# Graph attention of a perceiver block: squares on ScalarE, spread placings, and a gather cut in two

## The chip, the cores and the metric

The kernel runs on one core of a Trainium2 chip. The metric is the device time of one execution in microseconds (us), the median of several runs. A core has five engines that work side by side, each through its own instructions in order: PE (TensorE, matmuls; PEld is its weight load), DVE (VectorE), ACT (ScalarE), POOL (GpSimd) and SP (SyncE, which here only issues DMAs). They wait for each other on semaphores. TensorE's clock has two levels in the profile, 1.2 and 2.4 GHz; "PEclk" is the share granted.

## The reference, cut to what matters

The whole is a two-layer perceiver block. The change touches its first part alone, a graph attention over 16 latent rows (`LAT`) of 512 points with 32 channels, in two layers:

```python
gf = concat([center, neigh - center])          # per sorting method, 4 methods, 10 neighbours
x16 = allf[..., perm].reshape(B * N, k, total).astype(float16).astype(float32)
scores = einsum('bihd,bjhd->bhij', qh, qh) / sqrt(headdim)
out = einsum('bhij,bjhd->bihd', softmax(scores), qh)
h1 = einsum('oc,bnkc->bonk', W_conv1, out @ W_lin.T + b_lin)      # 32 channels; 64 in layer two
mu = h.mean(axis=(2, 3)); var = h.var(axis=(2, 3))                # over all points and neighbours
h = lrelu((h - mu) / sqrt(var + 1e-05)); feats = h.max(axis=-1)
```

The neighbours come from a sort of the points by four keys (argsort of Morton and Hilbert keys). Layer two does the same with the result of layer one and 64 output channels.

## The kernel before

The stage in question is `graph_rows`. It is a hardware loop of 4 iterations; each handles 4 latent rows (`NS`) as 8 passes `r`: passes 0 to 3 are the first layer of the four rows, passes 4 to 7 their second layer. `layer(r)` is 0 or 1. Here "first-layer pass" and "second-layer pass" are these. A pass is cut into 6 batches `k` = 0 to 5 (`NB`), five of 8 units of three points and one of 3 units. Step number `step` = 6 r + k, and each engine walks through the steps on its own, in an order that is written out by hand in its block. There are 48 steps and 6 more to drain, so about 54 per iteration.

In a step the work is a software pipeline over three batches. PE: `scores(step)` and `values(step)`, then `attention(step - 2)`. DVE: `shift(step)` (row maxima of the scores, line 1000, 1003, 1004), `keep_outputs(step - 2)` (line 1031 takes the attention's result out of PSUM into `h`, line 1041 `bn_stats` on it, line 1042 the maximum over neighbours), `turn_weights(step - 1)` (line 1022, a transpose of the placed weights), `normalise(step)` (lines 1011 to 1013). ACT: `put_in_place(step - 1)` (line 757, needs `normalise`; DVE's transpose waits for it), Exp of the step (line 787, needs `shift`), then `take_over(step + 1)`: `keep_values` (line 742; 2 copies in a first-layer batch, 4 in a second-layer one, through two PSUM banks, so that PE's third and fourth piece of values wait for ACT's first and second copy), and by k more: k = 2 `keep_raw(r + 1)` (lines 720 to 724, waits for PE's gather), k = 3 `keep_sorted(r + 1)` (lines 730, 733, waits for PE's swap). All of `take_over(step + 1)` stands ahead of `put_in_place(step)` on ACT.

For the next pass, PE does `gather(r + 1)` at k = 2 (line 811, 48 matmuls with the permutation matrices `perm`, then 8 of line 820, four matmuls in two parts) and `swap(r + 1)` at k = 3 (line 829); its input `parts` is made by DVE's `split(r + 1)` at k = 0. `centre_term(r)` (line 852) is at k = 0. In first-layer passes PE also compares sort keys for the next iteration (`compare`, line 462, 16 units in 4, 6 and 6 at k = 1, 4, 5), ACT turns each into a rank (`take_sign`, line 749), and two PSUM banks are shared, so that PE's third unit waits for ACT's first. In second-layer passes DVE turns the ranks of the same row into `perm` (`place`, line 470, 16 instructions of 128x512 in a pass, three a step, one at k = 5). The statistics of a finished pass are combined at k = 1 (`moments`, line 1048), averaged over partitions by PE at k = 3 and 4 (`average`, line 912), for which DVE waits in `deviations` (line 1057) and `variance` (line 1066), and applied at k = 4.

Ahead of the loop `first_ranks` computes the ranks for the first iteration and places all 64 of them.

## Time and profile before

| what | us |
|---|---|
| median of 3 runs | 3989.61 (3987.14 to 3995.76) |
| the profiled execution: its own time | 3984.25 |
| the span of its trace | 3982.5 |
| graph loop, first transpose to last | 262.18 to 1965.90 |
| one iteration of it (the second) | 696.84 to 1133.77 |
| its drain and the start of the next | 1089.56 to 1133.77 |

A profile page gives the busy time of each engine, busy tenths in 40 slices, DMA queues, the chain that ended last, and the costliest groups of instructions. The trace behind it answers more closely: groups of instructions in a stretch, busy time of each engine by window, who waited for whom, and instructions in order of time. In a row `[idle before <-releaser]` is how long the engine stood idle ahead of the instruction and whose work ended that.

### The profile page before, as it was taken

To read this page: it belongs to the slowest core of one execution; us is meant where nothing else is said; L and a number is where in the kernel's file an instruction comes from. 1 tells how busy PE (TensorE), PEld (TensorE's weight loads), DVE (VectorE), ACT (ScalarE), POOL (GpSimd) and SP (SyncE) were. 2 spreads that over 40 slices of the span, in tenths; PEclk is the share of its full clock that TensorE was granted. 3 is DMA by queue.
4 is the path that set the end of the run, shared out by engine and by line. 5 is a ranking of instruction groups with operands and counts; after the bars stand their busy time and mean duration, and the time that the engine had idled before them with its cause. 6 is when DMAs were issued, how large, how long until landed. Compare 5 with 4: busy or idle time off the path is not lost. (4 is left out here: it accounts for less than half of the span.)

```text
span 3982.5 us, 95292 instructions
## 1 busy us (share of the span) xinstructions
PE 3052.6 (77%) x39624; PEld 1865.5 (47%) x39816; DVE 2589.6 (65%) x5009; ACT 1824.9 (46%) x3573; POOL 946.4 (24%) x1370
## 2 busy tenths in 40 slices
PE   0178785887768775887659979988989989998656
PEld 0135564455644564556433345545545544554242
DVE  6568896789958896889737545545555655651252
ACT  0056543664346543654212256656656656661110
POOL 1023331333133222333104032322223222320000
PEclk9987887778877887778779989989989989998856
DMA  0111110111111111111012110000000000001100
GB/s 22 33 27 42 35 31 23 44 39 32 24 38 41 32 34 25 43 35 34 27 33 97 36 34 13 13 23 13 13 14 13 24 2 24 13 13 64 32 0 28
DMA packets 63836, 115.66 MB, mean 29 GB/s; under 512 B 21179, under 2 KB 25023, under 8 KB 59590
## 3 DMA queue, kind: packets, MB, share of 16 engines
q1 hardware_dynamic: 63366, 109.17, 9.8%
q8 instruction: 323, 5.29, 0.6%
q14 instruction: 147, 1.20, 0.1%
HBM read 51.53 MB, written 6.13 MB: 14 GB/s over the span
## 5 line engine op out<-in xcount | busy, mean ns | idle before, releaser
L682 POOL TENSOR_TENSOR a_x<-a_sorted,a_centre 128x240 f16<-128x240 f32 (+1 forms) x768 | 432.3, 594 | 983.7 <-PE ps L885 870.9
L1861 DVE RECIPROCAL at_R<-at_R 128x512 f32<-128x512 f32 x128 | 429.2, 3353 | 318.1 <-ACT at_R L1815 318.1
L742 ACT COPY a_values<-ps 128x512 f32<-128x512 f32 (+2 forms) x528 | 286.0, 577 | 312.3 <-PE ps L885 311.1
L1700 POOL TENSOR_SCALAR at_pr<-at_pr,at_sum 128x544 f32<-128x544 f32 x128 | 210.5, 1645 | 915.8 <-DVE at_sum L1883 915.8
L902 PE MATMUL ps<-a_fullT,a_values 128*32 128x32 f32 (+1 forms) x11008 | 300.5, 230 | 113.8 <-DVE a_fullT L1022 105.1
L885 PE MATMUL ps<-a_wnei,a_x 128*32 128x128 f16 (+1 forms) x11008 | 344.5, 282 | 25.5 <-ACT a_values L742 16.2
L902 PEld LDWEIGHTS ps<-a_fullT,a_values 128*32 128x32 f32 (+1 forms) x11008 | 277.8, 145 | 173.6 <-DVE a_fullT L1022 121.2
L868 PE MATMUL ps<-a_apart,a_x 128*32 128x128 f16 x5504 | 168.7, 254 | 236.1 <-DVE a_e L1000 104.4
L757 ACT ACTIVATE a_full<-a_e,g_own 128x320 f32<-128x320 f32 (+1 forms) x576 | 266.0, 529 | 130.2 <-DVE a_e L1013 130.2
L885 PEld LDWEIGHTS ps<-a_wnei,a_x 128*32 128x32 f16 x11008 | 253.5, 113 | 79.6 <-ACT a_values L742 45.3
L1000 DVE TENSOR_REDUCE a_e<-ps 128x160 f32<-128x480 f32 (+1 forms) x352 | 211.7, 636 | 76.9 <-PE ps L868 76.0
L1022 DVE STREAM_TRANSPOSE a_fullT<-a_full 128x1024 f32<-128x1024 f32 x192 | 217.8, 1134 | 13.2 <-ACT a_full L757 6.7
L1800 ACT ACTIVATE at_pr<-at_pr,at_mx 128x544 f32<-128x544 f32 x128 | 95.7, 748 | 270.1 <-DVE at_mx L1870 270.0
L462 PE MATMUL ps<-a_rk 4*128 4x512 bf16 (+1 forms) x512 | 191.8, 505 | 12.7 <-ACT ps L749 12.6
L1031 DVE SCALAR_TENSOR_TENSOR a_h<-ps,a_scale,a_cterm 128x240 f32<-128x240 f32 (+1 forms) x288 | 126.5, 439 | 114.1 <-PE ps L902 106.2
L1777 PE MATMUL ps<-at_PT,at_V 128*128 128x128 f32 x1280 | 178.4, 290 | 20.6 <-issue 18.2
L1777 PEld LDWEIGHTS ps<-at_PT,at_V 128*128 128x128 f32 x1280 | 164.8, 204 | 31.2 <-issue 29.7
L1738 PE MATMUL ps<-at_sq,ca_mean 128*128 128x512 f32 x256 | 139.8, 629 | 48.6 <-issue 48.6
L868 PEld LDWEIGHTS ps<-a_apart,a_x 128*32 128x32 f16 x5504 | 94.5, 107 | 168.9 <-issue 106.7
L787 ACT ACTIVATE a_e<-a_e 128x320 f32<-128x320 f32 x192 | 83.9, 437 | 185.4 <-DVE a_e L1004 185.2
L749 ACT ACTIVATE ps<-ps 128x512 f32<-128x512 f32 x256 | 149.7, 585 | 37.8 <-PE ps L462 34.5
L1800 ACT ACT_TABLE_LOAD x128 | 164.2, 1283 | 2.3
(438 smaller groups left out, 6582.4 us busy)
## 6 DMA issues: line engine op xcount, KB each, us to landing
a_apart<-a_x SPq DMA_DIRECT2D x768, 64.0 KB, 2.0
g_xn<-in_ctxT SPq DMA_DIRECT2D x17, 1024.0 KB, 4.9
pl_wq<-in_wq SPq DMA_DIRECT2D x8, 1024.0 KB, 5.8
po_wo<-in_wo SPq DMA_DIRECT2D x8, 1024.0 KB, 4.8
e_wb<-in_e_wb SPq DMA_DIRECT2D x2, 1024.0 KB
ca_wk<-in_wk SPq DMA_DIRECT2D x1, 2048.0 KB, 13.8
ca_wv<-in_wv SPq DMA_DIRECT2D x1, 2048.0 KB, 18.0
scratch_v_lat<-pl_vout SPq DMA_DIRECT2D x8, 256.0 KB, 2.0
```

The costliest lines, as they stand in the source:

```text
L682: ins = pool.tensor_tensor(custom(x16, HD * U_MAX * h, [[HD, nu], [KNN, 3], [1, KNN]]), custom(window, F_COLS * h + at, [[3, nu], [1, 3], ...
L742: act.copy(w.values[:, q % 3, us[0] * cols:(us[-1] + 1) * cols], g.ps[:, 4 + i % 2, 0:len(us) * cols]).then_inc(s.vkept, 1)
L757: ins = act.mul(custom(w.full[:, :], KNN * a, [[HD, slots(q)], [1, KNN]]), w.e[:, q % 2, 0:slots(q), :], g.own[:, a:a + 1])
L868: ins = pe.matmul(g.ps[HD * h:HD * (h + 1), bank, at:at + P], w.x16[:, q % 2, h, u, :], custom(w.apart[:, q % 2], (h * U_MAX + u) * HD, [[ ...
L885: ins = pe.matmul(g.ps[HD * h:HD * (h + 1), 4 + i % 2, at:at + cols], w.x16[:, q % 2, h, u, :], w.wnei[l][:, part, h, :], start=(part == 0 ...
L902: ins = pe.matmul(g.ps[row:row + o, 6, at:at + HD], w.values[:, q % 3, slot * o:(slot + 1) * o], w.fullT[:, q % 2, HD * slot:HD * (slot + ...
L1000: dve.tensor_reduce(w.e[:, q % 2, a:b, :], custom(g.ps[:, bank, :], 0, [[HD, b - a], [1, KNN], [KNN, 3]]), AX.X, ALU.max).then_inc(s.packe ...
L1022: dve.transpose(w.fullT[:, q % 2, 0:HD * slots(q)], w.full[:, 0:HD * slots(q)]).then_inc(s.attn, 1)
L1700: pool.tensor_scalar(t.pr[:, j % 2, :], t.pr[:, j % 2, :], t.sum[:, j % 2, 1:2], None, ALU.mult).then_inc(s.prob, 1)
L1777: ins = pe.matmul(g.ps[:, 7, 0:P], t.V[:, n, h * P:(h + 1) * P], t.PT[:, j % 2, n, :], start=(n == 0), stop=(n == NB))
L1800: act.activation(t.pr[:, j % 2, :], t.pr[:, j % 2, :], ACT.Exp, bias=t.mx[:, j % 2, 1:2], scale=ATT_SCALE, accum_out=t.sum[:, j % 2, 0:1]) ...
L1861: link(dve.reciprocal(t.R[:, j % 2, :], t.R[:, j % 2, :]))
```

## The change

1. Statistics of second-layer passes: DVE's `bn_stats` (two a batch) and the two `bn_aggr` go. The extraction from PSUM (`scalar_tensor_tensor`) also accumulates the sum (`accum_out`), the last batch takes it by a `tensor_reduce`, and batch 0 gives a pivot (minus its mean). ACT does two `Square` activations a batch about the pivot with `accum_out` (new function `square`, between Exp and `take_over`), waiting for `held` from DVE. `moments` becomes six small DVE instructions and stands behind the placings. DVE waits for `squared` before it overwrites `h`. First-layer passes keep `bn_stats`.
2. Placings: rows 2 and 3 are placed in passes 0 and 1 of the next iteration (16 each), rows 0 and 1 in passes 4 to 7 (8 each pass). `first_ranks` places only the first two rows.
3. PE: `attention(step - 2)` stands ahead of `centre_term`, `gather` and `swap`. The gather is cut: 24 of its 48 matmuls at k = 1 (`gather_early`), the rest and the copies at k = 2. The four compares of k = 1 move to k = 0, still ahead of the attention, and so do their signs on ACT.
4. SP loads the rank tables at k = 3 instead of 5.

```diff
+GATHER_EARLY = 6
...
-    rank_at = {1: range(0, 4), 4: range(4, 10), 5: range(10, UNITS)}
+    rank_at = {0: range(0, 4), 4: range(4, 10), 5: range(10, UNITS)}
...
+    def places(r, k):
+        if r < 2:
+            return [(2 + r, i) for i in range(3 * k, 3 * k + 3 if k < NB - 1 else UNITS)]
+        if layer(r):
+            x, half = divmod(r - NS, 2)
+            return [(x, UNITS // 2 * half + i) for i in (range(2 * k, 2 * k + 2) if k < 2 else (k + 2,))]
+        return []
...
-                if k == NB - 1 and r + 1 < NS:
+                if k == 3 and r + 1 < NS:
                     load_ranks(r + 1)
...
+            def square(q):
+                if not 0 <= q < NQ or not layer(q // NB):
+                    return
+                r, k = divmod(q, NB)
+                act.wait_ge(s.held, held(q) + 1)
+                for half in range(2):
+                    h = w.h[:, half, 0:valid(k)]
+                    if half:
+                        act.wait_ge(s.squared, 2 * held(q) + 1)
+                    act.activation(w.squares[:, 0:valid(k)], h, ACT.Square, bias=w.pivot[:, r % 2, half:half + 1],
+                                   accum_out=w.sums[:, r % 2, half, 1, k:k + 1]).then_inc(s.squared, 1)
...
-                    if k == 0:
-                        centre_term(r)
                     if not layer(r):
                         for i in rank_at.get(k, ()):
                             compare(r, i)
+                attention(step - 2)
+                if step < NQ:
+                    if k == 0:
+                        centre_term(r)
+                    if k == 1:
+                        gather_early(r + 1)
                     if k == 2:
-                        gather(r + 1)
+                        gather_late(r + 1)
                     if k == 3:
                         swap(r + 1)
-                attention(step - 2)
...
-                    link(dve.bn_stats(w.stats[:, r % 2, half, k, :], w.h[:, half, 0:n]))
+                    if not l:
+                        link(dve.bn_stats(w.stats[:, r % 2, k, :], w.h[:, half, 0:valid(k)]))
...
+                    dve.wait_ge(s.squared, 2 * held((r + 1) * NB))
+                    link(dve.tensor_reduce(w.total[:, :, :], w.sums[:, r % 2], AX.X, ALU.add))
...
-                    for i in places(k):
+                    for x, i in places(r, k):
                         place(dve, g, w, s, x, i)
+                if done is not None and k == 1:
+                    moments(done)
```

How the order changes on PE, steps k = 1 and 2 of a second-layer pass (a_apart is the scores' operand, a_wnei the values', a_fullT the attention's, a_perm the gather's). Before:

```order
L885 MATMUL ps<-a_wnei,a_x 32x256 x64
L902 MATMUL ps<-a_fullT,a_values 64x32 x12
L861 MATMUL ps<-g_mask,g_identb 128x512
L868 MATMUL ps<-a_apart,a_x 32x128 x16
L861 MATMUL ps<-g_mask,g_identb 128x512
L868 MATMUL ps<-a_apart,a_x 32x128 x16
L885 MATMUL ps<-a_wnei,a_x 32x256 x64
L811 MATMUL ps<-a_perm,a_parts 32x512 x48
L820 MATMUL ps<-a_feat,g_copies 128x128 x4
L902 MATMUL ps<-a_fullT,a_values 64x32 x32
```

The same place in the change:

```order
L925 MATMUL ps<-a_wnei,a_x 32x256 x64
L942 MATMUL ps<-a_fullT,a_values 64x32 x12
L834 MATMUL ps<-a_perm,a_parts 32x512 x24
L901 MATMUL ps<-g_mask,g_identb 128x512
L908 MATMUL ps<-a_apart,a_x 32x128 x16
L901 MATMUL ps<-g_mask,g_identb 128x512
L908 MATMUL ps<-a_apart,a_x 32x128 x16
L925 MATMUL ps<-a_wnei,a_x 32x256 x64
L942 MATMUL ps<-a_fullT,a_values 64x32 x32
L834 MATMUL ps<-a_perm,a_parts 32x512 x24
L860 MATMUL ps<-a_feat,g_copies 128x128 x4
```

Half the gather now stands a step earlier, and the attention stands ahead of the other half.

On ACT, from the Exp of batch 1 to the Exp of batch 3 of such a pass, in the change (L736 to L740 is `keep_raw`, L746 and L749 `keep_sorted`, L775 `put_in_place`, L788 the squares):

```order
L817 ACTIVATE a_e<-a_e 128x320 [waits graph_shifted]
L788 ACTIVATE a_squares,a_sums<-a_h,a_pivot 128x80 [waits graph_held]
L788 ACTIVATE a_squares,a_sums<-a_h,a_pivot 128x80 [waits graph_squared]
L758 COPY a_values<-ps 128x512 [waits graph_mixed,graph_valued] x4
L736 COPY a_raw<-ps 128x512 [waits graph_gathered]
L737 COPY a_raw<-ps 128x4
L740 COPY a_centre<-ps 128x4x128 [waits graph_centred]
L775 ACTIVATE a_full<-a_e,g_own 128x32x10 [waits graph_attn,graph_normed]
L775 ACTIVATE a_full<-a_e,g_own 128x32x10 x2
L817 ACTIVATE a_e<-a_e 128x320 [waits graph_shifted]
L788 ACTIVATE a_squares,a_sums<-a_h,a_pivot 128x240 [waits graph_held]
L788 ACTIVATE a_squares,a_sums<-a_h,a_pivot 128x240 [waits graph_squared]
```

Before, the same rows stand without the L788 ones, in the same order; nothing else moved on ACT here.

On PE at the end of a first-layer pass and k = 0 of the next (a_rk are the compares, a_centre the centre term). Before:

```order
L868 MATMUL ps<-a_apart,a_x 32x128 x16
L885 MATMUL ps<-a_wnei,a_x 32x128 x64
L852 MATMUL ps<-a_centre,a_wcen 128x129 x12
L902 MATMUL ps<-a_fullT,a_values 32x32 x32
L861 MATMUL ps<-g_mask,g_identb 128x512
```

The same place in the change:

```order
L908 MATMUL ps<-a_apart,a_x 32x128 x16
L925 MATMUL ps<-a_wnei,a_x 32x128 x64
L464 MATMUL ps<-a_rk 128x512 x8
L942 MATMUL ps<-a_fullT,a_values 32x32 x32
L892 MATMUL ps<-a_centre,a_wcen 128x129 x12
L901 MATMUL ps<-g_mask,g_identb 128x512
```

The eight matmuls of four compares have come ahead of the attention of batch 4, and the centre term behind it.

## Rows read from the trace of the kernel before

**Rows 1.** Windows: busy PE, PEld, DVE, ACT, POOL, PEclk; passes 1 and 5, second iteration.

```profile
746.33:789.83 43.50, 37.37 (x994) 21.66 (x992) 37.38 (x83) 29.05 (x73) 15.62 (x31) 0.74 0.18 42
933.33:989.87 56.54, 44.09 (x1025) 34.25 (x1019) 52.35 (x122) 25.12 (x53) 16.80 (x32) 0.83 0.13 32
```

**Rows 2.** Instructions by form, DVE in pass 5: busy, mean ns, idle before.

```profile
L470 DVE TENSOR_SCALAR a_perm<-g_targets,a_rank 128x512 bf16<-128x512 f16 x16 | 5.8, 412 | 0.1
L1031 DVE SCALAR_TENSOR_TENSOR a_h<-ps,a_scale,a_cterm 128x240 f32<-128x240 f32 x10 | 4.7, 466 | 1.7 <-PE ps L902 1.4 <-DVE a_var L1066 0.2
L1041 DVE BATCH_NORM_STATS2 a_stats<-a_h 128x6 f32<-128x240 f32 x10 | 4.1, 410 | 0.3
```

**Rows 3.** Waits of DVE in the second iteration: total us, times, longest.

```profile
DVE a_h L1031 <- PE ps L902: 27.1, 17, 5.7
DVE a_var L1066 <- PE ps L912: 4.8, 5, 1.6
```

**Rows 4.** Instructions by form over the whole span, DVE's narrow form.

```profile
L1041 DVE BATCH_NORM_STATS2 a_stats<-a_h 128x6 f32<-128x80 f32 x48 | 11.7, 244 | 1.7
```

**Rows 5.** Instructions by form over the whole span: ACT.

```profile
L787 ACT ACTIVATE a_e<-a_e 128x320 f32<-128x320 f32 x160 | 74.5, 465 | 157.5 <-DVE a_e L1004 157.4
L749 ACT ACTIVATION_READ_ACCUMULATOR ps<-ps 128x1 f32 x256 | 49.5, 193 | 0.0
L1800 ACT ACT_TABLE_LOAD x128 | 164.2, 1283 | 2.3
L1809 ACT ACTIVATE at_sq<-ps 128x512 f32<-128x512 f32 x128 | 75.1, 587 | 0.0
```

**Rows 6.** Timeline of pass 5, k = 2 and 3: start us, us, engine, line.

```profile
991.27 2.76 PE L811 MATMUL ps<-a_perm,a_parts 128*32 128x512 bf16 x48
...
995.05 2.06 PE L902 MATMUL ps<-a_fullT,a_values 128*64 128x32 f32 x64
...
995.64 1.47 ACT L757 ACTIVATE a_full<-a_e,g_own 128x320 f32<-128x320 f32 x3
...
999.93 1.25 DVE L1022 STREAM_TRANSPOSE a_fullT<-a_full 128x1024 f32<-128x1024 f32 x1
...
1000.49 1.11 PE L829 MATMUL ps<-a_raw,g_pick 128*32 128x138 f32 x32
```

**Rows 7.** Timeline one and two batches later in the same pass.

```profile
1003.52 0.61 PE L912 MATMUL ps<-a_mv,g_avg 128*128 128x1 f32 x4
...
1005.34 0.15 DVE L1057 COPY a_mean<-ps 128x1 f32<-128x1 f32 x1
...
1018.61 3.63 PE L902 MATMUL ps<-a_fullT,a_values 128*64 128x32 f32 x64 [2.51 <-DVE a_fullT L1022]
```

**Rows 8.** Timeline of a first-layer pass, end of k = 0 and k = 1.

```profile
779.94 0.76 PE L902 MATMUL ps<-a_fullT,a_values 128*32 128x32 f32 x64
...
781.32 0.46 DVE L1031 SCALAR_TENSOR_TENSOR a_h<-ps,a_scale,a_cterm 128x240 f32<-128x240 f32 x1
...
782.85 1.04 PE L462 MATMUL ps<-a_rk 4*128 4x512 bf16 x4
...
785.38 0.40 PE L902 MATMUL ps<-a_fullT,a_values 128*32 128x32 f32 x24
```

**Rows 9.** Timeline, k = 2 of pass 0 of the third iteration.

```profile
1147.43 1.47 ACT L757 ACTIVATE a_full<-a_e,g_own 128x320 f32<-128x320 f32 x3
...
1147.69 0.47 DVE L1031 SCALAR_TENSOR_TENSOR a_h<-ps,a_scale,a_cterm 128x240 f32<-128x240 f32 x1 [5.48 <-PE ps L902]
...
1149.07 1.25 DVE L1022 STREAM_TRANSPOSE a_fullT<-a_full 128x1024 f32<-128x1024 f32 x1
```

**Rows 10.** Timeline, DVE in `first_ranks`: two turns of its cycle.

```profile
219.86 0.68 DVE L525 SCALAR_TENSOR_TENSOR a_values<-ps,a_values 128x512 bf16<-128x512 f32 x1
...
220.78 0.88 DVE L470 TENSOR_SCALAR a_perm<-g_targets,a_rank 128x512 bf16<-128x512 f16 x3
221.57 0.68 DVE L525 SCALAR_TENSOR_TENSOR a_values<-ps,a_values 128x512 bf16<-128x512 f32 x1
```

More of the change, by code:

```diff
@@ L566, in group @@
         return r // runs * NS + r % NS
-    def places(k):
-        return range(3 * k, 3 * k + 3 if k < NB - 1 else UNITS)
+    def places(r, k):
[5 more added lines that the diff above has]
+        return []
     def variances(r):
@@ L780, in _ @@
             take_over(0)
-            for step in range(NQ + 1):
-                if step >= 1:
+            for step in range(NQ + 2):
+                if 1 <= step <= NQ:
                     put_in_place(step - 1)
@@ L787, in _ @@
                     act.activation(flat(e), flat(e), ACT.Exp, scale=INV_SQRT_HD).then_inc(s.exped, 1)
+                square(step - 2)
                 take_over(step + 1)
@@ L797, in bank7, with gather_some, gather_early @@
                 writes[0] += 1
-            def gather(r):
-                x = r % NS
+            def gather_some(r, some):
+                for i in some:
+                    p, c = divmod(i, NCH)
+                    for m in range(METHODS):
+                        ins = pe.matmul(g.ps[C_IN * m:C_IN * (m + 1), 2, :], w.parts[:, p, c, :],
+                                        w.perm[:, r % NS, m, c, :], start=(i == 0), stop=(i == 3 * NCH - 1),
+                                        skip_group_check=True)
+                return ins
+            def gather_early(r):
                 pe.wait_ge(s.parts, made(r))
+                if r in (2, 3):
+                    pe.wait_ge(s.perm, UNITS * (r - 1))
                 if r == runs:
-                    pe.wait_ge(s.perm, UNITS)
+                    pe.wait_ge(s.perm, UNITS * 3)
                 if made(r) > 1:
@@ L933, in _ @@
             if first:
-                gather(0)
+                gather_early(0)
+                gather_late(0)
                 swap(0)
```

77 lines of the change are left out of this document (47 added, 30 removed).

## The prediction

> **What bounds the kernel now.** I read the page first: DVE is busy 65% and PE 77% of the span, an average over stages. The graph loop is 1704 us of it, so I read that by windows, one pass at a time. A second-layer pass lasts 56.5 us and DVE is busy for 52.4 of them, ACT for 25.1; a first-layer pass lasts 43.5 us with DVE busy 37.4 and PE 37.4 at a granted clock of 0.74 [rows 1]. The reader should see that ACT is nearly idle where DVE is full. The waits of DVE come next: in one iteration it stands 27.1 us for PE's attention and 4.8 us for PE's average [rows 3]; most of that lies in first-layer passes (in pass 5 only 1.7 us stand ahead of line 1031 [rows 2]). So second-layer passes are bound by DVE's own instructions, and every microsecond taken off DVE there shows until the next wait. First-layer passes swing between PE and DVE. The timeline then shows the chain that will be next: at k = 2 PE's gather ends at 994.0, its copies at 995.05, ACT places the weights from 995.64 to 997.11, and DVE comes to transpose them only at 999.93 [rows 6]: 2.8 us of slack. One step later the average ends at 1004.13 and DVE asks for it at 1005.34 [rows 7]: 1.2 us of slack.
>
> **Second-layer passes, what leaves DVE.** Ten wide `bn_stats` at 0.410 and two narrow at 0.244, with about 0.03 between instructions, are 5.0 us a pass [rows 2, 4]. Eight placings fewer at 0.412 + 0.03 are 3.5 us [rows 2]. The two `bn_aggr` go; their price lies between the narrow and the wide `bn_stats`, taken 0.3 each, 0.6 us. Together 9.1 us.
>
> **What comes to DVE.** Six small instructions for the moments: the trace has none of this form in this place; the nearest are the mean's copy, 0.15 [rows 7], and the narrow `bn_stats`, 0.24 [rows 4], so with handovers of 0.03 to 0.1 they are 1.1 to 2.0, taken 1.2. Pivot 0.2, the reduce of the last batch 0.3 (the bounds are again 0.15 and 0.41). Twelve accumulator reads: between nothing and 0.19, which ACT's take [rows 5]; DVE's line 525 accumulates too, and of its cycle of 1.71 only 0.15 is left beside its 0.68 and the placings' 0.88 [rows 10], so I take 0.05 each, 0.6, upper bound 2.3. Semaphore increments 0.2. Together 2.5 us (1.7 to 5.1). Net 6.6 us less for DVE in a pass.
>
> **What it costs elsewhere.** A batch gives ACT two squares of 240 values. Exp of 320 values is 0.465 and an accumulator read 0.193 [rows 5]; the second waits for the first, so a batch costs ACT 1.1 to 1.4, taken 1.3. ACT has 31 us idle in the pass, so the sum is nothing; the place is what counts. The squares stand ahead of `keep_values`, so PE's third and fourth piece of values come that much later, and behind them the attention, which now comes ahead of the gather and the swap.
> At k = 2 the end of placing moves from 997.1 by +0.9 (narrow squares), +2.06 (attention first [rows 6]) and -1.4 (half of the gather's 2.76 [rows 6] is a step earlier, in time in which PE waits) to 998.7. DVE arrives at 999.93 less the 0.4 that it waited, 0.55 + 0.89 for statistics and 0.45 for one placing, plus 1.1 for moments, pivot and reduce: 998.7. The 2.8 us of slack are gone, the stall 0 to 0.5.
> At k = 3 ACT does Exp at 998.7, wide squares to 1000.5, copies to 1002.9 (1.6 us later than before). Then PE attention 2.06 to 1004.3, swap 1.1, average 0.6 [rows 6, 7]: 1006.1. DVE asks 5.4 us after its transpose began [rows 6, 7], less 0.6 for two placings: 1003.5. Stall 2.3 to 2.6 where 1.2 was slack. At k = 4 the same chain (squares, copies, attention, average) ends some 0.4 after DVE. Stalls together 3.0 a pass, and 3.6 of the 6.6 us remain.
> Passes 5, 6 and 7 give 3.6 each, 11 us. Pass 4 has only four of the six batches to save on, but it loses a wait for the gather of at least the mean 1.6 us [rows 3], no squares stand in its k = 2, and its centre term leaves the attention's way: 5.5 us. The drain gives 1 (two batches of statistics, less the longer moments). Second-layer sum: -17.5 us an iteration.
>
> A rule speaks against this half of the change. The Trainium skill, page "ScalarE: Activation LUTs", section "Rules for kernel authors", says to leave multiplications and additions to VectorE, which is the faster engine per element. That compares engines in isolation; by that rule alone the squares would be a loss, here the trace shows the fast engine full and the slow one idle for more than half of the pass.
>
> **First-layer passes.** Passes 0 and 1 get 16 placings each, 16 x 0.44 = 7.1 us [rows 2]. Of these only what lies in steps without a wait shows. Waits for PE follow at k = 2, 4 and 5, where PE and ACT work through compares and DVE arrives early: they hide the placings of k = 1, 3 and 4. In pass 0 those of k = 0 and 1 are hidden too (DVE stands 5.5 us at k = 2 [rows 9]). That leaves 1.2 in pass 0 and 2.7 in pass 1.
> Compares at k = 0: four take PE from 782.85 to 785.38, 2.5 us, until the attention can run [rows 8]. At k = 1 nobody waited for that attention. At k = 0 DVE's `keep_outputs` started without a wait at 781.32, 0.6 us after the attention's end at 780.70 [rows 8]; with +2.5 and some -0.7 for the centre term, which now follows it, it ends 1.2 us too late, with the handover 1.4. Three passes (1, 2, 3) pay it: 4.2 us.
> The gather's wait at k = 2, one of the 17 that take 1.6 on average [rows 3], goes for DVE's `keep_outputs`, but not for the transpose: ACT's placing stands behind `keep_raw`, which waits for the gather. In pass 0 DVE waited until 1147.69, yet the placing ended only at 1147.43 + 1.47 = 1148.90 [rows 9]. The gather's end moves by -1.6 (half of it) and +0.8 (attention), so 0.8 can be won, and the early half delays the next scores by up to 1 us. I count -0.7 for pass 0 and -0.3 for the others.
> Sum: 1.2 + 2.7 + 4.2 - 0.7 - 0.9 = +6.5, with 0.5 for PE's steps that start later, +7 us an iteration.
>
> **Before the loop.** `first_ranks` runs in a cycle of 1.71 us for three units, of which three placings are 0.88 [rows 10]. For the second half of 64 units they go; PE and ACT then set the pace, and I take 1.3 instead of 1.7 for 11 cycles: -4.5 us (0 to -6.5).
>
> **Sum.** 4 x (-17.5 + 7) - 4.5 = -46.5 us. The profiled execution took 3984.25, outside its span of 3982.5 lie 1.8 us; it goes to 3937.8. It stands 5.4 below the median of the runs, so the median goes to 3943 us. SP's earlier table load costs nothing: the tables are needed three steps later.
>
> **Rivals.**
> *The new waits don't form.* For it: PE idles less in second-layer passes, where it now falls to 1.2 GHz after its waits (the attention takes 3.63 behind a 2.51 us wait [rows 7], 2.06 without [rows 6]). At the higher clock throughout, values and gather catch up and the stalls stay small. The price: 3.0 x 3 + 2 in the second layer and 2 in the first, 13 us an iteration, 52 in all: 3891 us. Against: ACT's squares are in the chain and do not get faster with PE.
> *Slower.* The place is steps k = 2 to 4 of second-layer passes. PE waits for ACT twice there by some 2 us (squares ahead of the copies). If the clock drops each time, attention takes 3.63 instead of 2.06 in three steps, 4.7 us a pass, all of it in the chain to the average. Sixteen passes: +75, so 4018 us. It decides from 2.9 us a pass on, two attentions of three. For it: the granted clock of 0.83 [rows 1] already means a third of the time at 1.2 GHz. Against: in the same steps before, the attention took 2.06 [rows 6].
> *It evens out.* The compares at k = 0 and the placings, which take 0.29 alone (three in 0.88 [rows 10]) and 0.41 on average [rows 2], and so more in the worst places, cost first-layer passes 7 + 5 us, and stalls are 1.5 us larger in the second layer: 4 x 11.5 = 46, so 3989 us.
> *A table switch.* ACT's Square might not share a table with Exp. Line 1800 (Exp) shows one load of 1.283 for each of its 128 runs, line 1809 (Square) none of its own [rows 5], so I expect none. If it did: 96 batches by 2.6, less 1.5 of slack each, +105, so 4048 us.
> The table of sets in the Trainium skill ("ScalarE: Activation LUTs", "Table sets: the hidden batching unit") does not name square beside exp; its rule, batch by set, would give that last case, and the row on line 1809 speaks against it.
>
> **How the numbers follow.** Forecast 0.52 (between 3915 and 3980), no new waits 0.20, evened out 0.12, slower 0.13, table switch 0.03. A measurement of this kernel tells about 0.2%, 8 us. Faster: 0.52 + 0.20 + 0.02 = 0.74; within: 0.09; slower: 0.17. The range reaches down to 3893, where nearly all of the no-wait case lies, and up to 3998, past the evened-out case: left out are the slower case, the switch, and a tail below.
>
> **What would show it.** In the profile of the changed kernel: `bn_stats` 144 instead of 288 times; squares 0.4 to 0.5 us each without table loads; second-layer passes of 51 to 53 us; new DVE waits at the mean's copy (k = 3, 2 us) and small ones at the variance (k = 4); ACT's placing as releaser of the transpose at k = 2; passes 2 and 3 up by 1, pass 1 by 4 us; a wait of 1 to 1.5 us for the attention at k = 0. Second-layer passes near 49 us would mean the first rival, a clock below 0.8 there the second, a wait at k = 0 that is missing that the compares are cheaper than I think. What would make it wrong most: the order on ACT, which I hold to be the new chain.

## The result, and the profile after

The changed kernel takes 3933.1 us (3930.9 to 3936.1) where the kernel before takes 3988.9 (3987.1 to 3995.8): ratio 0.9857, interval 0.984 to 0.9875, or 56 us less. 47 us had been forecast. Its profiled execution has a span of 3929.9 us, 52.6 less than before.

Windows of the second iteration, passes 1 and 5 (columns as in [rows 1]: length, busy PE, PEld, DVE, ACT, POOL, granted clock, DMA share, GB/s):

```profile
729.28:773.48 44.20, 35.06 (x962) 20.27 (x972) 40.94 (x96) 28.19 (x73) 15.31 (x31) 0.81 0.16 40
...
905.51:959.87 54.36, 41.99 (x1009) 32.91 (x1015) 47.79 (x119) 30.57 (x77) 16.34 (x32) 0.91 0.15 35
```

Against [rows 1], pass 5 is only 2.2 us shorter though DVE has 4.6 us less to do in it. Pass 1 is 0.7 longer here (0.3 shorter in the mean of four iterations) though DVE has 3.6 us more to do, and PE's clock there is 0.81 instead of 0.74. The waits of DVE in the same iteration, to be read beside [rows 3]:

```profile
DVE a_h L1078 <- PE ps L942: 10.4, 10, 1.9
DVE a_mean L1117 <- PE ps L952: 9.2, 5, 3.4
...
DVE a_var L1126 <- PE ps L952: 5.1, 5, 1.5
```

The wait for the attention fell from 27.1 to 10.4 us. A new one came at the mean: 9.2 us, of which 1.2 are in the drain and were there before, where 1.2 us of slack had been in pass 5 [rows 7]. The wait at the variance, 4.8 us before and 5.1 now, moved: before, it lay in the first-layer passes and the drain, now it lies in passes 2, 3, 5 and 7 and the drain.

These rows are of the second iteration, and the iterations differ. In the second and fourth, passes 5 and 6 wait 2.1 and 3.4 us at the mean and 1.1 and nothing at the variance. In the first and third they wait 0.3 us at the mean and 1.6 to 1.8 at the variance. Pass 5 takes 54.4 us in the one pair and 54.6 in the other.

Forms of DVE in pass 5 (busy, mean ns, idle before), beside [rows 2] and [rows 4]:

```profile
L1097 DVE TENSOR_REDUCE a_peak<-a_h 128x24 f32<-128x240 f32 x10 | 4.0, 403 | 1.0 <-DVE a_h L1078 0.6 <-DVE a_pivot L1091 0.2
L472 DVE TENSOR_SCALAR a_perm<-g_targets,a_rank 128x512 bf16<-128x512 f16 x8 | 3.3, 434 | 0.0
...
L1078 DVE DVE_READ_ACCUMULATOR a_h<-ps,a_scale,a_cterm 128x1 f32 x10 | 0.8, 83 | 0.0
...
L1107 DVE COPY a_mv<-a_total 128x2 f32<-128x2 f32 x1 | 0.5, 539 | 0.0
```

The loop pass by pass, from the starts of DVE's transposes (a pass is counted from its batch 0 to the next pass's batch 0), mean of the four iterations:

| part of an iteration, us | before | after | change | forecast |
|---|---|---|---|---|
| end of pass 7, drain, restart, first step of pass 0 | 58.4 | 58.4 | 0.0 | -1 |
| rest of pass 0 | 34.6 | 37.0 | +2.4 | +0.5 |
| pass 1 | 44.0 | 43.7 | -0.3 | +3.8 |
| passes 2 and 3 | 88.0 | 85.1 | -2.9 | +2.2 |
| pass 4 | 54.6 | 48.2 | -6.4 | -5.5 |
| passes 5 and 6 | 112.0 | 109.0 | -3.0 | -7.2 |
| first five steps of pass 7 | 44.3 | 43.0 | -1.3 | -3.6 |

The sum is -11.5 us an iteration where -10.5 was forecast. (The column sums to -10.8; the forecast also had +0.5 for PE's later steps in the first layer, and had rounded 10.8 for passes 5 to 7 up to 11.) But the first layer gave 0.8 us where 7 were to be lost, and the second 10.7, drain included, where 17.5 were to be won. Two errors of 8 and 7 us cancelled. The experiments had to find both.

### The profile page after: what moved, and what is told of

Read it like the earlier page. It is cut to its first block and busy times, and to the rows that moved or that the text cites. A ratio compares the mean times of both kernels' runs of the same rounds, so it can differ in the third digit from the quotient of the medians.

```text
span 3929.9 us, 95926 instructions
## 1 busy us (share of the span) xinstructions
PE 3014.2 (77%) x39624; PEld 1833.2 (47%) x39816; DVE 2543.2 (65%) x5041; ACT 1912.4 (49%) x3957; POOL 940.0 (24%) x1370
## 5 line engine op out<-in xcount | busy, mean ns | idle before, releaser
L925 PE MATMUL ps<-a_wnei,a_x 128*32 128x128 f16 (+1 forms) x11008 | 323.2, 272 | 92.8 <-ACT a_values L758 92.0
L925 PEld LDWEIGHTS ps<-a_wnei,a_x 128*32 128x32 f16 x11008 | 241.4, 108 | 137.1 <-ACT a_values L758 116.8
L775 ACT ACTIVATE a_full<-a_e,g_own 128x320 f32<-128x320 f32 (+1 forms) x576 | 266.4, 531 | 31.8 <-DVE a_e L1057 31.8
L908 PE MATMUL ps<-a_apart,a_x 128*32 128x128 f16 x5504 | 160.7, 244 | 139.5 <-DMA a_apart<-a_x 80.1
L1805 PE MATMUL ps<-at_kT,at_qb 128*128 128x512 f32 x256 | 141.5, 636 | 7.3 <-DVE at_pr L1925 6.7
```

The source lines that it names most:

```text
L775: ins = act.mul(custom(w.full[:, :], KNN * a, [[HD, slots(q)], [1, KNN]]), w.e[:, q % 2, 0:slots(q), :], g.own[:, a:a + 1])
L908: ins = pe.matmul(g.ps[HD * h:HD * (h + 1), bank, at:at + P], w.x16[:, q % 2, h, u, :], custom(w.apart[:, q % 2], (h * U_MAX + u) * HD, [[ ...
L925: ins = pe.matmul(g.ps[HD * h:HD * (h + 1), 4 + i % 2, at:at + cols], w.x16[:, q % 2, h, u, :], w.wnei[l][:, part, h, :], start=(part == 0 ...
```

## Experiments

Each kernel below is the changed one with one edit unless said otherwise. Ratios are to the kernel before on the same chip, with their intervals. The steps are counted as VectorE makes them: in step k it turns the weights of batch k - 1, so "from k = 1 to 2" is from its transpose of batch 0 to that of batch 1. Pass times in the text are means over the four iterations of one trace.

| kernel | us | ratio |
|---|---|---|
| changed | 3933.1 | 0.9857 (0.984 to 0.9875) |
| stats_back | 3931.5 | 0.9854 (0.9835 to 0.9873) |
| attention_last | 3969.4 | 0.9955 (0.9939 to 0.9972) |
| gather_whole | 3971.6 | 0.9953 (0.9936 to 0.997) |
| compares_k1 | 3927.3 | 0.9845 (0.9828 to 0.9862) |
| squares_behind | 3892.6 | 0.9757 (0.9741 to 0.9774) |
| gather_first_l2 | 3929.6 | 0.9853 (0.9836 to 0.9869) |
| placings_back | 3949.6 | 0.9894 (0.9875 to 0.9914) |
| both | 3881.2 | 0.9729 (0.9713 to 0.9745) |
| order_alone | 3971.9 | 0.9956 (0.9943 to 0.9968) |
| late_no_squares | 3930.7 | 0.9855 (0.9837 to 0.9873) |
| attention_first | 3953.6 | 0.9908 (0.9891 to 0.9924) |
| both_compares_k1 | 3876.7 | 0.9723 (0.9707 to 0.9739) |

### Squares taken out: the half of the change that gave nothing

```diff
-                square(step - 2)
...
-                    if not l:
-                        link(dve.bn_stats(w.stats[:, r % 2, k, :], w.h[:, half, 0:valid(k)]))
+                    link(dve.bn_stats(w.stats[:, r % 2, half, k, :], w.h[:, half, 0:valid(k)]))
```

> The changed kernel with the second layer's statistics by bn_stats and bn_aggr again: no squares on ScalarE, no accumulated sums, no pivot. Placings, order on PE and the gather stay as changed. Theory 1, by the sizes of the prediction: VectorE gets 5.6 us of statistics back a pass and loses 2.5 us of small work, and the stalls of 3.0 us go, so all in all no change, 3930 to 3940 us. Theory 2, by the trace of the changed kernel: beside 5.5 us of statistics the new small work measures 4.7 us (moments 1.8, pivot 0.3, accumulator reads and their gaps 1.2, last batch and waits 1.4), so the squares save VectorE only 0.8 us a pass, while the waits at the mean and the variance cost 3.3 us. Then this kernel is faster than the changed one by 2 to 2.5 us in three passes of four iterations, about 25 us: 3908 us, and the waits at the mean (k = 3) are gone. Rival: VectorE's work is all that counts, the waits only move: slower, 3945 us or more.

3931.5 us, no difference from the changed kernel: the time is that of theory 1. Theory 2 fell on its first number: DVE is busy for 50.5 us in pass 5, so the squares save it 2.7 us (0.5 of it are cheaper placings), not 0.8.

```profile
913.66:967.01 53.35, 43.77 (x1029) 34.29 (x1031) 50.53 (x114) 24.25 (x52) 16.81 (x32) 0.84 0.14 34
```

Yet this pass is 1.0 us shorter than with squares. The squares cost 1.0 us in pass 5 and 0.7 in pass 6 and gain 0.3 in the five steps of pass 7 and 4.3 in pass 4. With them the drain is 1.6 longer and the first step of pass 0 0.6 shorter. In the time of a run nothing is left that can be told from noise: in passes 5 and 6, which have squares in every step, what they take off DVE comes back as waits.

### Squares moved behind the copies: the chain

```diff
-                square(step - 2)
-                take_over(step + 1)
+                take_over(step + 1, step - 2)
...
                     keep_values(q, n)
+                square(sq)
```

> The changed kernel with ScalarE's two squares of a batch behind the copies of the values instead of ahead of them; all else as changed. Theory: in the changed kernel PE waits 2.1 us at k = 3 and 2.0 us at k = 4 for a copy that stands behind the squares, and its clock falls behind it (values 1.82 instead of 1.11 us, attention 2.86 instead of 2.06); the average, and with it VectorE, is late by that. With the copies first the waits of 2 to 3.4 us at the mean and 1.1 to 1.5 us at the variance go, about 3 us in passes 5 to 7, while the squares fit into ScalarE's wait of 2.8 us for the gather and of 3.3 us for the swap: 8 to 9 us an iteration, 3900 us. Rival: the squares stand ahead of the placing in any case, so ScalarE's chain from Exp to placing is as long as before and VectorE waits for the placing or for the squares themselves instead: 3925 to 3940 us.

3892.6 us, 40 us less than the changed kernel, with no instruction added or taken away. In the changed kernel the timeline of pass 5, k = 3, shows the chain (start us, us, engine, line, in brackets the wait before and who ended it):

```profile
914.41 0.49 ACT L788 ACTIVATE a_squares<-a_h,a_pivot 128x240 bf16<-128x240 f32 x1
914.81 0.19 ACT L788 ACTIVATION_READ_ACCUMULATOR a_squares<-a_h,a_pivot 128x1 f32 x1
915.03 0.49 ACT L788 ACTIVATE a_squares<-a_h,a_pivot 128x240 bf16<-128x240 f32 x1
915.43 0.19 ACT L788 ACTIVATION_READ_ACCUMULATOR a_squares<-a_h,a_pivot 128x1 f32 x1
915.52 1.05 ACT L758 COPY a_values<-ps 128x512 f32<-128x512 f32 x2
916.14 1.82 PE L925 MATMUL ps<-a_wnei,a_x 128*32 128x256 f16 x32 [2.11 <-ACT a_values L758]
917.89 2.86 PE L942 MATMUL ps<-a_fullT,a_values 128*64 128x32 f32 x64
920.68 1.15 PE L869 MATMUL ps<-a_raw,g_pick 128*32 128x138 f32 x32
921.75 0.61 PE L952 MATMUL ps<-a_mv,g_avg 128*128 128x1 f32 x4
922.40 0.16 DVE L1117 COPY a_mean<-ps 128x1 f32<-128x1 f32 x1 [2.08 <-PE ps L952]
```

The squares hold the first copy back by 1.1 us, PE waits 2.1 us for it, and behind that wait its values take 1.82 and its attention 2.86 us. The granted clock is at its lower level there: 0.50 in the window of the changed kernel from 916.30 on.

```profile
916.30:919.60 3.30, 3.30 (x64) 2.68 (x58) 3.20 (x8) 1.45 (x3) 1.26 (x4) 0.50 0.02 5
```

The clock does not fall behind every such wait. In the first iteration of the same trace PE waits as long at the same place, and the clock stays at 1.00 over the values and the attention; it falls 10 us later, in k = 4, and stays at 0.50 for 17 us:

```profile
493.54 1.11 PE L925 MATMUL ps<-a_wnei,a_x 128*32 128x256 f16 x32 [2.12 <-ACT a_values L758]
494.57 2.06 PE L942 MATMUL ps<-a_fullT,a_values 128*64 128x32 f32 x64
498.28 0.16 DVE L1117 COPY a_mean<-ps 128x1 f32<-128x1 f32 x1 [0.32 <-PE ps L952]
503.30:520.30 17.00, 15.05 (x200) 13.11 (x193) 13.50 (x35) 7.48 (x20) 6.79 (x15) 0.50 0.14 33
```

So PE's wait alone leaves VectorE 0.3 us of wait at the mean, and with the lower clock on top it is 2.1. The same place in the second iteration with the squares behind:

```profile
910.10 1.11 PE L926 MATMUL ps<-a_wnei,a_x 128*32 128x256 f16 x32 [0.79 <-ACT a_values L758]
...
911.75 0.50 ACT L788 ACTIVATE a_squares<-a_h,a_pivot 128x240 bf16<-128x240 f32 x1
911.75 2.06 PE L943 MATMUL ps<-a_fullT,a_values 128*64 128x32 f32 x64 [0.54 <-DVE a_fullT L1067]
...
914.82 0.61 PE L953 MATMUL ps<-a_mv,g_avg 128*128 128x1 f32 x4
...
915.46 0.16 DVE L1118 COPY a_mean<-ps 128x1 f32<-128x1 f32 x1
```

Values 1.11 and attention 2.06, DVE does not wait, and the squares run beside the attention. PE's waits for the copies in one iteration, before the change, in the changed kernel and in this one (total us, times, longest):

```profile
PE ps L885 <- ACT a_values L742: 4.1, 16, 0.3
```

```profile
PE ps L925 <- ACT a_values L758: 23.4, 18, 2.2
```

```profile
PE ps L926 <- ACT a_values L758: 9.9, 19, 1.1
```

Passes 5, 6 and the five steps of 7 are shorter by 2.7, 2.8 and 4.5 us, and pass 5 is so by 2.5 us in the iteration whose clock had fallen at k = 3 and by 2.7 in the first, where it had not. None of these passes has a wait at the mean or the variance left. The rival (ScalarE's chain is as long in any case) fell.

### PE's order undone

```diff
-                attention(step - 2)
-                if step < NQ:
                     if k == 0:
                         centre_term(r)
...
                         swap(r + 1)
+                attention(step - 2)
```

The attention now stands behind centre term, compares, gather and swap, and the compares behind the centre term.

> The changed kernel with PE's attention behind centre term, compares, gather and swap, as before the change; the gather stays cut in two and the compares at k = 0. Theory 1, by the prediction: the wait for the gather's second half at k = 2 shows only in part, since the placing on ScalarE stands behind the gather anyway: 0.3 us in passes 1 to 3, 0.7 in pass 0, 1.6 in pass 4, some 13 us in all, 3946 us. Theory 2: in the trace of the changed kernel the step k = 1 to 2 is shorter by 0.8 to 1.6 us in passes 1 to 3 and by 2.6 in pass 4, all from this order; then undoing it costs 6 to 7 us an iteration, 3958 us. Rival: attention ahead of the swap delays the chain swap, sorted, placing, mean in second-layer passes as much as it gains elsewhere: 3928 to 3936 us.

3969.4 us, 36 us slower; theory 2 had 25, the prediction's own size 13. The loss does not sit where either put it, though. The step k = 1 to 2 of passes 2 and 3 did not change (+0.1, -0.2). Passes 1 and 2 lose 4.6 and 3.4 us, 2.6 of it in each from k = 5 to k = 1 of the next pass. Waits of PE in the second iteration, then the place, k = 1 of pass 2:

```profile
PE ps L834 <- DVE a_parts L1029: 21.1, 8, 3.2
```

```profile
786.03 2.75 PE L834 MATMUL ps<-a_perm,a_parts 128*32 128x512 bf16 x24 [2.13 <-DVE a_parts L1029]
788.57 0.54 PE L942 MATMUL ps<-a_fullT,a_values 128*32 128x32 f32 x24
...
789.18 0.31 DVE L1077 SCALAR_TENSOR_TENSOR a_h<-ps,a_scale,a_cterm 128x90 f32<-128x90 f32 x1 [1.03 <-PE ps L942]
```

The early half of the gather waits 2.1 us for DVE's `split`, then takes 2.75 instead of 1.48 us, and the attention stands behind both. The slow matmuls are not the doing of that wait: the granted clock had been at 0.50 since 778, which is before it.

```profile
778.20:791.70 13.50, 10.43 (x268) 6.51 (x272) 10.07 (x23) 5.45 (x14) 2.46 (x4) 0.50 0.17 42
```

In the changed kernel the attention has gone ahead when the gather waits at the same place:

```profile
767.73 0.36 PE L942 MATMUL ps<-a_fullT,a_values 128*32 128x32 f32 x24
770.54 1.48 PE L834 MATMUL ps<-a_perm,a_parts 128*32 128x512 bf16 x24 [2.44 <-DVE a_parts L1030]
```

At this place the cut of the gather needs the new order. That the order, undone alone, takes just the cut's gain with it is not shown: it costs 36 us and the cut undone alone 38 (next section), but no run undoes both. In passes 5 to 7 the old order is better by 2.2 to 2.5 us over the two steps from k = 2 to 4.

### The gather uncut

```diff
-GATHER_EARLY = 6
+GATHER_EARLY = 0
```

> The changed kernel with all 48 matmuls of the gather at k = 2, behind the attention. Theory 1: the half that moves back (1.4 us) delays ScalarE's placing at k = 2 and all behind it, so the stall at the mean in passes 5 to 7 grows by 1.4 us each and first-layer passes lose 0.3 to 0.8 us: 5 to 6 us an iteration, 3955 us. Rival: the early half takes as much from the scores at k = 1 and from the clock as it gives at k = 2: 3930 to 3937 us.

3971.6 us, 38 us slower where 22 were expected. Its executions spread from 3958.0 to 3980.9 us, and the trace is of the slowest, so the steps below show some 9 us more than the median. Waits of DVE in one iteration:

```profile
DVE a_fullT L1067 <- ACT a_full L775: 15.5, 7, 5.2
DVE a_mean L1118 <- PE ps L953: 14.2, 5, 4.5
```

The first was 2.2 us in the changed kernel: DVE now waits at its transpose for ScalarE's placing, which waits for the gather. Steps k = 1 to 2 grow by 1.1 to 1.2 us in passes 1 to 3 and by 2.2 in pass 0; passes 4 to 6 lose 2.7, 1.1 and 1.1. The prediction had counted 0.3 and 0.7 at that first-layer step for cut and order together.

### Compares at k = 1 again

```diff
-    rank_at = {0: range(0, 4), 4: range(4, 10), 5: range(10, UNITS)}
+    rank_at = {1: range(0, 4), 4: range(4, 10), 5: range(10, UNITS)}
```

> The changed kernel with the four compares of k = 0 at k = 1 again, with their signs. Theory 1, by the prediction: the wait for the attention at k = 0, 0.6 to 1.2 us in the trace of the changed kernel in passes 1 to 3 (the prediction had 1.4), goes: 3 to 4 us an iteration, 3920 us. Rival: the early half of the gather has to wait at k = 1 for the four signs, which puts 1 to 2 us into the chain to the placing at k = 2: 3935 to 3950 us.

3927.3 us, 6 us less, with an interval that overlaps the changed kernel's: between the theory's 3920 and no difference, and not the rival's loss. From k = 5 to 1, passes 0 to 2 gain 1.8, 1.3 and 1.5 us: the prediction's 1.4 for the compares was right. From k = 1 to 2, passes 1 to 3 lose 0.8, 0.9 and 1.0: this gain of the move to k = 0 was in no term of the prediction. In pass 0 that step loses 2.3, against a drain that is 2.1 shorter.

### Only the gather's second half ahead of the attention

```diff
+                if step < NQ and k == 2 and layer(r):
+                    gather_late(r + 1)
                 attention(step - 2)
...
-                    if k == 2:
+                    if k == 2 and not layer(r):
                         gather_late(r + 1)
```

> The changed kernel with the gather's second half ahead of the attention at k = 2 of second-layer passes, as before the change, and nowhere else. Theory: with the whole order undone, passes 5 to 7 got 0.9 to 1.6 us shorter from k = 2 to 3 and 0.7 to 1.6 us from k = 3 to 4, and only 0.2 to 0.4 us longer at k = 2, because the placing, the Exp behind it, squares and copies start 2 us earlier; if that is the gather's place alone, each of these passes gains 1.5 to 2 us and pass 4 loses 0.5: 5 us an iteration, 3915 us. Rival: what helped there was the swap ahead of the attention at k = 3; then this gives 0.3 us or less a pass and costs at k = 2: 3930 to 3938 us.

3929.6 us, no difference that can be told, where the theory had 3915. Pass 5 is 0.2 shorter, pass 6 0.6 longer. The rival holds as to the time; what made the old order better in passes 5 to 7 was not followed further, since moving the squares removes the wait in any case.

### Placings back in second-layer passes

```diff
...
-        if r < 2:
-            return [(2 + r, i) for i in range(3 * k, 3 * k + 3 if k < NB - 1 else UNITS)]
         if layer(r):
-            x, half = divmod(r - NS, 2)
-            return [(x, UNITS // 2 * half + i) for i in (range(2 * k, 2 * k + 2) if k < 2 else (k + 2,))]
+            return [(r - NS, i) for i in range(3 * k, 3 * k + 3 if k < NB - 1 else UNITS)]
         return []
```

> The changed kernel with the placings as before the change: 16 in each second-layer pass, none in passes 0 and 1, all 64 ahead of the loop. Squares, order on PE and gather stay as changed. Theory 1, by the prediction's sizes: VectorE gets 3.5 us more in each second-layer pass, 2.7 to 3.9 us less in passes 0 and 1, and 4.5 us more once: some 10 us an iteration, 3975 us. Theory 2, by the trace of the changed kernel: the eight placings more are the fast ones (0.35 us, while those beside GpSimd's subtractions take 0.70), 1.8 us more in a pass, and in passes 5 to 7 the waits of 2 to 3.4 us at the mean take up part of it; passes 0 and 1 give back 1.6 us each at most: 2 to 4 us an iteration and 4.5 us once, 3950 us. Rival: the waits take up all of it: 3928 to 3938 us.

`first_ranks` places all 64 again. 3949.6 us, as theory 2 had it: 16 us slower. This number is loose: the executions lie between 3939.3 and 3961.6 us, and the interval meets the changed kernel's at its end. The trace is of the slowest, 30 us above the changed kernel's, and it is these 30 us that the following differences make up. The loop starts 4.2 us later (261.9 against 257.7). Pass 4 loses 3.2 us, pass 5 1.8, pass 6 1.0, the first five steps of pass 7 lose 0.6; pass 1 stays the same, and pass 0 loses 0.8 though its placings are gone.

### Placings away from GpSimd's subtractions

```diff
-            return [... for i in (range(2 * k, 2 * k + 2) if k < 2 else (k + 2,))]
+            return [... for i in (range(2 * k - 4, 2 * k - 2) if k > 1 else ())]
```

with the squares' move on top.

> The changed kernel with the squares behind the copies and, in second-layer passes, no placings at k = 0 and 1 but two each at k = 2 to 5. Theory: the four placings of k = 0 and 1 run beside GpSimd's subtractions and take 0.70 us each, those of k = 2 to 5 take 0.35 us; where VectorE sets the pace that saves 1.4 us a pass on top of the squares' move, 5 us an iteration: 20 us less than the kernel with the squares' move alone, 3880 us. Rival: the placing at k = 2, behind the gather, sets the time of VectorE's transpose, so what it saves at k = 0 and 1 it waits at k = 2: within 5 us of the kernel with the squares' move alone.

3881.2 us, 11 us less than with the squares' move alone, between theory and rival; the intervals just meet. In the changed kernel a pair of placings at k = 1 lies inside GpSimd's four subtractions:

```profile
907.55 2.75 POOL L698 TENSOR_TENSOR a_x<-a_sorted,a_centre 128x240 f16<-128x240 f32 x4 [5.39 <-PE ps L925]
...
907.96 1.31 DVE L472 TENSOR_SCALAR a_perm<-g_targets,a_rank 128x512 bf16<-128x512 f16 x2
```

With both moves no placing stands there, but other instructions of VectorE do, the multiplication (0.49 elsewhere) and two small ones of `moments`:

```profile
896.83 2.55 POOL L698 TENSOR_TENSOR a_x<-a_sorted,a_centre 128x240 f16<-128x240 f32 x4 [3.57 <-PE ps L926]
```

```profile
897.51 0.84 DVE L1058 TENSOR_TENSOR a_e<-a_e,a_rsum 128x320 f32<-128x320 f32 x1
...
898.87 0.54 DVE L1108 COPY a_mv<-a_total 128x2 f32<-128x2 f32 x1
```

With the squares' move alone the placings stand at this place and take the delay, the multiplication has 0.64 us, and the small copy falls behind the subtractions:

```profile
905.26 0.17 DVE L1108 COPY a_mv<-a_total 128x2 f32<-128x2 f32 x1
```

And one of the new places is no better than the old ones. At k = 3 the pair stands inside subtractions again:

```profile
913.64 2.60 POOL L698 TENSOR_TENSOR a_x<-a_sorted,a_centre 128x240 f16<-128x240 f32 x4 [6.99 <-PE ps L926]
...
915.09 1.31 DVE L472 TENSOR_SCALAR a_perm<-g_targets,a_rank 128x512 bf16<-128x512 f16 x2
```

Over the whole run the slow placings fall from 69 to 34 of 288, which would be 12 us, but DVE's busy time falls only from 2536.3 to 2530.5 us, and in pass 5 it does not fall at all (47.6 and 47.9). So the expectation that the moved placings take 0.35 us was wrong at k = 3, and part of what they save is handed to their neighbours. Step k = 1 to 2 is only 0.1 us shorter than with the squares' move alone. The gain lies from k = 0 to 1 (0.8 us behind passes 5 and 6, 1.1 and 1.4 behind passes 4 and 3), and 0.2 to 0.4 us each are lost at k = 2 to 4.

### Of the change, only PE's side

Squares out as above and placings back as above.

> The changed kernel with bn_stats in the second layer and the placings as before the change: of the change only the order on PE (attention ahead of centre term, gather and swap), the gather cut in two, the compares at k = 0 and the earlier table load are left. Theory 1, by the prediction's sizes: in first-layer passes 0.3 to 0.7 us a pass won at k = 2 against 4.2 us an iteration lost at k = 0, in second-layer passes 1 to 2 us won: 3980 us, no difference from before. Theory 2, by the runs so far: undoing the order cost 36 us, undoing the cut 38 us, undoing squares nothing and placings 16 us; if these add up, this part alone carries some 40 of the 56 us: 3947 us. Rival: parts help each other, and without the relief of VectorE the order gives half of that: 3965 us.

3971.9 us, 19 us less than before; far from 3947, and between theory 1's 3980 and the rival's 3965. First-layer passes gain 5.9 us an iteration (3.7 of it in the first step of pass 0, against 1.7 more at the drain), passes 5 and 6 lose 0.3 and 2.3. So the parts do not add. From here the spread placings (stats_back) bring 40 us, and squares on top nothing; or the squares (placings_back) bring 22 us, and the spread on top 16. Either relief of DVE is worth less behind the other. A reading that fits is that the second finds passes 5 to 7 already waiting for PE; the loose number of placings_back makes the size of this uncertain by some 10 us.

### The best kernel without squares

`late_no_squares`: squares out, placings at k = 2 to 5.

> The changed kernel with bn_stats in the second layer and two placings each at k = 2 to 5 of second-layer passes: the kernel with both moves, but without squares. Theory: squares save VectorE 2.7 us a pass (47.8 instead of 50.5 busy in pass 5), and once they stand behind the copies nothing is paid for it, so this kernel is slower than the one with both moves by 2.7 us in four passes of four iterations: 43 us, 3924 us. Rival: the waits for PE take up half: 3900 us.

3930.7 us, 50 us more than with squares behind the copies (the kernel of both moves, 3881.2), where 43 were expected. The same squares that are worth nothing ahead of the copies are worth 50 us behind them. Moving the placings without that gains nothing either (3930.7 against 3931.5).

### Attention ahead of the compares

On the kernel with both moves:

```diff
+                attention(step - 2)
+                if step < NQ:
                     if not layer(r):
                         for i in rank_at.get(k, ()):
                             compare(r, i)
-                attention(step - 2)
```

> The kernel with both moves (squares behind the copies, placings at k = 2 to 5), and in first-layer passes PE's attention ahead of the compares too. Theory: VectorE's waits for the attention at k = 0, 4 and 5 of first-layer passes (1.5 to 2.6 us each in the trace of that kernel, seven in an iteration) are the compares ahead of it; they go, and the later signs delay ScalarE's placing by 0.8 us: 3 to 5 us an iteration, 3865 us. Rival: the placing stands behind the signs on ScalarE, which come later by the attention, so VectorE waits at its transpose instead: 3876 to 3895 us.

3953.6 us, 72 us slower, the rival's mechanism and more than its size. DVE's wait for the attention falls from 11.5 to 2.9 us an iteration, and in its place stands:

```profile
DVE a_fullT L1067 <- ACT a_full L775: 24.5, 9, 4.3
```

The signs stand ahead of the placing on ScalarE, in order, and the transposes behind it. Passes 0 to 3 lose 3.6 to 4.5 us each.

### The fastest

Both moves and the compares at k = 1.

> The kernel with both moves (squares behind the copies, placings at k = 2 to 5) and the four compares of k = 0 at k = 1 again. Theory: in the changed kernel that move took 1.3 to 1.8 us from the steps k = 5 to 1 of passes 0 to 2 and gave back 0.8 to 1.0 us at k = 1 to 2 (2.3 in pass 0, most of it against a shorter drain). With both moves VectorE waits longer at k = 0 (0.7 to 2.6 us), so more of the first is there to win: 1.5 us an iteration, 3875 us. Rival: PE sets the pace of the whole pass by now, the same matmuls take the same time wherever they stand: 3879 to 3885 us.

3876.7 us, near the expected 3875, against 3881.2 with overlapping intervals, so that this last step can't be told from noise. The ratio is 0.9723, 110 us less than before, twice the change's gain.

## Why the prediction was right, and where it was not

The forecast was 3943, the time is 3933.1, in the range and within 10 us. That the number came so close is in part luck: the first layer was forecast 8 us an iteration too slow and the second 7 us too fast. By its own steps:

**DVE's work in second-layer passes, -6.6 us: measured -4.6.** The statistics' half was forecast at 3.1 (5.6 out, 2.5 in) and measures 2.2 (pass 5 of stats_back against the changed kernel, 2.74, less 0.5 for placings). The new instructions cost more: six moments 1.6 where 1.2 was taken; accumulator reads 0.08 each; and 0.16 of wait in front of each maximum. The moments are dear only beside GpSimd's subtractions, where a `COPY` of two columns takes 0.54 us; behind them it takes 0.17, and the six together 1.0. The 0.2 for semaphore increments had no row, and no run shows such a term; the waits in front of the maxima are what stands there. All is inside the bound of 5.1 that was kept.

The placings' half was forecast at 3.5 and measures 2.5 (5.8 against 3.3). Here [rows 2] was misread: 16 times the mean of 0.412 is 6.6 us, but the busy time in the same row is 5.8, since the records of neighbouring placings overlap. A placing takes 0.36 us of DVE's time on the average, and eight are 2.9. The rest is that the 0.412 is a mean over fast ones (0.35) and slow ones (0.7), and mostly fast ones went. The rows with the fast value, [rows 10], stood in the prediction and were used only for `first_ranks` and for one rival.

**New stalls, 3.0 us: the chain was right, its parts less so.** Over passes 5 to 7 of all four iterations the waits at the mean and the variance are 2.9 us a pass. But the wait at the mean, forecast at 2.3 to 2.6, is 2.1 in pass 5 and 3.4 in pass 6 only in two of the iterations, those in which the clock falls at k = 3; in the other two it is 0.3 in these passes, and the wait at the variance, forecast at 0.4, is 1.6 to 1.8. All that is not DVE's work grew by 2.4 us in pass 5 of the second iteration (54.36 - 47.79 against 56.54 - 52.35). What the prediction had as its slower rival, the clock, is therefore part of the stall and not beside it: in that pass 0.7 us in the values and 0.8 in the attention at k = 3, and as much at k = 4, together 3.0 us (a third fall, at k = 5, adds 0.4 in the attention). The slack of those steps takes a part. Over the pass the granted clock is still no lower than before, 0.84 to 0.91 against 0.83 to 0.84.

**Pass 4: -5.5 forecast, -6.4 measured.** Right in size, though one reason was not: its first squares do stand at k = 2. **The drain, -1:** it grew by 3.7 us and the first step of pass 0 fell by 3.8, together nothing. **`first_ranks`, -4.5:** the loop starts at 257.67 instead of 262.18. That it is so exact is luck: in the eleven traces with this `first_ranks` the loop starts between 255.3 and 260.3, 4.1 us earlier on the average than in the three with the old one.

**First-layer passes, +7 us: measured -0.8.** The worst step. The compares' +1.4 a pass was right. Three terms were not. (1) The wait at k = 2 was said to come back at the transpose, 0.3 us a pass net; in passes 1 to 3 that step got 0.8, 1.6 and 1.1 shorter. The argument rested on pass 0, where ScalarE's placing is late, and was carried over to the others. It also left out that compares which leave k = 1 make way for the gather: putting them back alone takes 0.8, 0.9 and 1.0 of this, so their move cost 0.5 us a pass net and not 1.4. (2) Placings in passes 0 and 1 were to cost 3.9 us and cost 1.4 and 0.2 (stats_back against order_alone). (3) PE's matmuls take less time: 35.1 us in pass 1 at a clock of 0.81, against 37.4 at 0.74. No term had that. Over the four iterations the granted clock of pass 1 is 0.80 to 0.81 in the changed kernel and 0.73 to 0.74 before, 0.71 to 0.81 with the gather uncut and 0.68 to 0.72 with the attention last. Whether the higher clock shortens the pass or the closed gaps raise the clock is not told apart by these runs.

**Signs.** The squares take 0.49 us without a table load, and the new wait at the mean is there, as named. `bn_stats` was to stand 144 times and stands 96 times, 80 wide and 16 narrow: a slip in counting, since the second layer had 192 of the 288. Second-layer passes were to take 51 to 53 us, and passes 5 and 6 take 54.5. Passes 2 and 3 were to get 1 us longer and pass 1 4 us; they got shorter by 0.9, 2.0 and 0.3. At k = 0 of passes 1 to 3 the wait for the attention was to be 1 to 1.5 us and is 0.5 to 2.6, on the average 1.1.

**Rivals.** No table load stands at the squares' line, so the table switch fell, as [rows 5] had said. The page of the Trainium skill ("ScalarE: Activation LUTs", "Table sets: the hidden batching unit") names only a part of what the set with exp holds, so its list had left this open. The rule of the same page ("Rules for kernel authors") to use VectorE for additions and multiplications came closer than expected: ahead of the copies the squares are worth nothing, behind them 50 us. The clock of 1.2 GHz was at work at k = 3 to 5, but not in the size of a loss.

**What would have made the prediction wrong** was named as "the order on ACT, which I hold to be the new chain". Moving two instructions there was worth 40 us. It did not make the forecast wrong, since the place was costed; what was missed is that another place costs so much less.

## What to carry to other kernels

Work that goes to an idle engine has a place as well as a price: look at what is queued behind it on that engine, and put it where the engine waits for others, not where others wait for it. When two parts of a change relieve the same engine, cost the second against the waits that the first leaves, not against the trace of before. A mean duration in a group with two levels is no price for taking members out; ask which members go, and compare the mean times the count with the busy time of the row. When an instruction is slow because of what runs beside it on another engine, moving it away may hand the delay to whatever takes its place.

## What the hardware showed that was not expected

A placing has two speeds. Alone, one takes 0.35 us, a pair 0.61 and three 0.87; beside GpSimd's subtractions a pair takes up to 1.31, and DVE's multiplication of 320 values 0.84 to 0.93 instead of 0.49. Of the 288 placings of the changed kernel 61 take 0.69 us or more, and all 61 lie beside subtractions of 240 columns; 19 more lie beside them and take 0.35 to 0.5. Small instructions are hit too: the copy of two columns in `moments` takes 0.54 us 12 times and 0.17 the 4 times that no subtraction runs beside it, and 0.17 all 16 times once the squares are moved.

The Trainium skill ("SBUF — State Buffer", "SBUF: two separate sides") says that VectorE and GpSimd share one pair of ports under an exclusive lock, held for a whole instruction. That the slow placings all lie beside GpSimd's subtractions, and that the delay passes to the neighbours when the placings leave, fits that; why some of them stay fast there was not followed.

PE's clock can fall behind a wait of 2 us for one copy, and need not. In two iterations of four it fell at k = 3 of pass 5: values 1.82 instead of 1.11, attention 2.86 instead of 2.06. There a delay of 1.1 us on ScalarE became one of 2.8 us for whoever stands behind the attention: 1.3 more wait (2.11 against 0.79), 0.7 in the values and 0.8 in the attention. In the other two the same wait of 2.12 us left values at 1.11 and attention at 2.06, and only the 1.3 us remained.
